# One-hots of a lookup unit: one comparison of two repeated operands in place of two comparisons with a scalar

## What was changed

Both rows of a unit are compared by one instruction over 2 x 256 elements. The ids are repeated along the row axis and the two row numbers along the sample axis. The buffers, the semaphores and the order stay as they are.

```diff
-                k, part = divmod(u, UNITS_PER_TABLE)
                 if u % UNITS_PER_PART == 0:
 
                     dve.wait_ge(ids_ready[u // UNITS_PER_PART], (c + 1) * 16)
 
                 dve.wait_ge(unit_free, c * N_UNITS + u + 1)
-                table_ids = ids_all[u // UNITS_PER_PART][0:LOOKUP_PARTS, k % TABLES_PER_PART, :]
-                for r in range(UNIT_ROWS):
-                    row = part * UNIT_ROWS + r
-                    last = nc.vector.tensor_scalar(one_hot[u % UNIT_RING][:, r, :], table_ids,
-                                                   row_number[0:LOOKUP_PARTS, row:row + 1], None, ALU.is_equal)
-                last.then_inc(unit_ready, 1)
+                k, row = u // UNITS_PER_TABLE % TABLES_PER_PART, u % UNITS_PER_TABLE * UNIT_ROWS
+                shape = [LOOKUP_PARTS, UNIT_ROWS, CHUNK]
+                table_ids = ids_all[u // UNITS_PER_PART][0:LOOKUP_PARTS, k:k + 1, :].to_broadcast(shape)
+                table_rows = row_number[0:LOOKUP_PARTS, row:row + UNIT_ROWS].unsqueeze(2).to_broadcast(shape)
+                nc.vector.tensor_tensor(one_hot[u % UNIT_RING][:, :, :], table_ids, table_rows, ALU.is_equal
+                                        ).then_inc(unit_ready, 1)
```

## The program it belongs to

```python
e = jnp.stack([tbl_0[ids[:, 0]], ..., tbl_26[ids[:, 26]]], axis=1)     # 2048 x 27 x 128
dot_products = jnp.einsum('bnd,bmd->bnm', e, e)
r, c = np.tril_indices(27, k=-1)
z = dot_products[:, c, r]
h = jnp.concatenate([z, dense_ctx], axis=1)                            # 2048 x 367
h = jnp.maximum(h @ W_top1 + b_top1, 0.0)                              # 512
h = jnp.maximum(h @ W_top2 + b_top2, 0.0)                              # 256
y = h @ W_top3
```

## Baseline

| | |
|---|---|
| median of three runs | 539.97 us |
| the three runs | 544.18, 532.40, 539.97 us |
| the profiled execution's own time | 536.18 us |
| its span | 534.4 us |
| TensorE matmul busy | 412.5 us (77%) |
| VectorE busy | 254.1 us (48%) |
| GpSimd busy | 299.4 us (56%) |
| ScalarE busy | 143.1 us (27%) |

### Its profile

One profiled execution on the slowest core, in us unless ns is written; L12 is line 12 of the kernel. 1 busy time (PEld: TensorE's weight loads), 2 busy tenths in 40 slices (PEclk: granted clock), 3 DMA queues, 4 the chain that ended last, 5 costly groups with the idle time before them and its releaser, 6 DMA issues.

```text
span 534.4 us, 9199 instructions
## 1 busy us (share of the span) xinstructions
PE 412.5 (77%) x3024; PEld 385.1 (72%) x3024; DVE 254.1 (48%) x751; ACT 143.1 (27%) x318; POOL 299.4 (56%) x279
## 2 busy tenths in 40 slices
PE   3547895883977986797868986599875969799867
PEld 2447894873877976787867976598775968698845
DVE  4458972551634555434644555334653346453300
ACT  2333231220222321242222321233221322133313
POOL 6755375685772576656565576646665465654000
PEclk9758997995786998999797998989796997879989
DMA  8965415241163213442162412432161421532220
GB/s 193 246 167 149 105 36 128 66 112 44 32 151 54 79 46 78 110 77 72 34 146 46 95 49 76 107 72 71 36 138 40 78 71 34 143 60 63 30 55 0
DMA packets 69933, 45.29 MB, mean 85 GB/s; under 512 B 54855, under 2 KB 58311, under 8 KB 69912
## 3 DMA queue, kind: packets, MB, share of 16 engines
q1 hardware_dynamic: 59577, 26.86, 22.1%
q0 software_dynamic: 8704, 17.84, 13.5%
q10 hardware_dynamic: 1630, 0.31, 0.4%
HBM read 39.02 MB, written 5.98 MB: 84 GB/s over the span
## 4 chain that ended last, share of the span: by engine, by line
PE 62%; another core or an unknown queue 14%; issue 11%; DVE 7%; DMA 3%; ACT 2%; POOL 1%; ACTq 0%; DVEq 0%; POOLq 0%; SPq 0%
PE lookup_ps L490 27%; PE gram_ps L507 18%; PE layer_ps L524 6%; PE layer_ps L536 5%; PE gather_ps L475 5%; DVE one_hot L735 5%; PE layer_ps L544 1%; DMA rows<-tbl,index 1%; DVE table_lo L742 1%; DMA gram_dram<-gram 1%; DVE gram L280 1%; ACT gram L280 1%; POOL rows L445 1%; ACT z_hi L612 0%
## 5 line engine op out<-in xcount | busy, mean ns | idle before, releaser
L445 POOL DMA_INDIRECT rows<-tbl,index x272 | 298.6, 1098 | 189.9 <-issue 73.2
L735 DVE TENSOR_SCALAR one_hot<-ids_all,row_number 125x256 fp32r<-125x256 int32 x648 | 199.0, 366 | 187.7 <-PE lookup_ps L490 94.4
L490 PE MATMUL lookup_ps<-one_hot,table_hi 125*128 125x256 f32 x640 | 197.5, 334 | 64.3 <-DVE one_hot L735 33.1
L490 PEld LDWEIGHTS lookup_ps<-one_hot,table_hi 125*128 125x128 f32 x640 | 135.6, 212 | 77.0 <-issue 51.8
L490 PE MATMUL lookup_ps<-one_hot,table_lo 125*128 125x256 f32 x640 | 176.5, 301 | 1.6 <-issue 1.5
L507 PE MATMUL gram_ps<-emb 128*108 128x108 f32 x1024 | 134.3, 281 | 44.0 <-issue 21.2
L507 PEld LDWEIGHTS gram_ps<-emb 128*108 128x108 f32 x1024 | 123.7, 194 | 47.3 <-issue 21.8
L490 PEld LDWEIGHTS lookup_ps<-one_hot,table_lo 125*128 125x128 f32 x640 | 135.7, 212 | 3.1 <-issue 2.9
L598 ACT ACTIVATE emb<-gather_ps 128x384 f32<-128x384 f32 (+1 forms) x80 | 42.7, 534 | 92.2 <-remote 52.2
L280 DVE COPY gram<-gram_ps 108x432 f32<-108x432 f32 x64 | 38.5, 602 | 52.7 <-remote 35.5
L280 ACT COPY gram<-gram_ps 108x432 f32<-108x432 f32 x64 | 33.1, 518 | 106.1 <-PE gram_ps L507 65.7
(11 more groups left out here) (36 smaller groups left out, 116.5 us busy)
## 6 DMA issues: line engine op xcount, KB each, us to landing
ids_all<-lookup_ids SPq DMA_DIRECT2D x44, 256.0 KB
gram_dram<-gram SPq DMA_DIRECT2D x62, 91.1 KB
emb<-tbl SPq DMA_DIRECT2D x10, 448.0 KB
rows<-tbl,index POOLq DMA_INDIRECT x272
z<-gram_dram SPq DMA_DIRECT2D x14, 117.0 KB
z<-gram_dram SPq DMA_DIRECT2D x7, 104.0 KB
emb<-w SPq DMA_DIRECT2D x3, 192.0 KB
emb<-tbl SPq DMA_DIRECT2D x10, 52.0 KB
```

The lines of the kernel that those rows point to most:

```text
L445: pool.indirect_dma_start(rows[g][:, j * DIM:(j + 1) * DIM], None, tables[f], bass.IndirectOffsetOnAxis(index[p][:, h, f:f + 1], 0)).then_ ...
L490: last = nc.tensor.matmul(lookup_ps[k % LOOKUP_BANKS], table[:, k, row, :], one_hot[u % UNIT_RING][:, r, :], start=(row == 0 and table is ...
L735: last = nc.vector.tensor_scalar(one_hot[u % UNIT_RING][:, r, :], table_ids, row_number[0:LOOKUP_PARTS, row:row + 1], None, ALU.is_equal)
```

## A guess before measuring

The prediction took TensorE to set the pace, with VectorE serving it. On the chain, 44 comparison units at 0.08 us each added 3.5 us, giving 544 us, range 534 to 558.

## Timing with the edit

Faster: a run takes 1.5% less time than it did.

The changed kernel took 530.43 us (median of ten runs, 523.67 to 542.79) against 538.98 us for the kernel before in the same runs (532.40 to 545.70). The ratio is 0.985 with an interval of 0.978 to 0.992, so the change made the kernel faster by about 1.5%. A ratio called trimmed leaves out the slow runs, those more than 1.5% above the fastest of their kernel; this one is trimmed, and over all ten runs of each kernel it is 0.984 (0.977 to 1.000). The profiled execution after took 528.28 us, with a span of 526.5 us against 534.4. The mean granted clock of TensorE, as a share of full speed, was 0.887 in it against 0.882, and TensorE's busy time rose from 412.5 to 416.2 us, so the gain is not one of the clock.

What follows compares the result with a forecast made beforehand.

Steps and rivals of the forecast that it cites:

- The cost of one comparison: On VectorE, the new two-tensor comparison ends 0.69 us after its start and holds the engine for about 0.59 us.
- The price of the change by itself: On the chain that ended last, 44 units whose ends come later, at 0.08 us each: 3.5 us.
- the rest of the chain stays as it is: In the forecast's sum, only the comparisons, 5% of 534 us on the chain, change: about 27 us, or 44 units.
- Halving the number of instructions saves nothing that a row shows: On VectorE, turning 648 comparisons into 324 brings no saving that a profile row shows.
- the sum: Comparisons on the chain, about 27 us or 44 units, at 0.08 us each add 3.5 us, so 544 us.
- The most likely outcome by the forecast: Whole kernel's time within 2% of before: chance 0.67, against 0.06 for faster and 0.27 for slower by over 2%.

## Afterwards

### Why the prediction was wrong

**The main cause.** The kernel got faster because TensorE stands idle less while GpSimd issues its gathers. In those stretches TensorE's semaphore increments reach the other engines up to 11 us after the matmul's recorded end; VectorE and ScalarE wait for them, and TensorE for VectorE and ScalarE. TensorE's idle time fell from 121.9 to 110.3 us in the two profiled executions, while its busy time rose from 412.5 to 416.2 us: together the 7.9 us by which the span fell. The part of the idle time with late releases outstanding fell from 89.4 to 72.8 us; other ways to match releases with their matmuls give a fall of 10 to 20 us. That this gain takes the gathers is shown by runs that issue 80 of the 272 and leave the other gathered tables at zero: there no increment was over 0.4 us late, the old comparisons took 394.14 us and the new ones 395.45 us, so the change costs 0.3%. How a change to VectorE's comparisons shortens these idle times is not shown.

**The cost of one comparison: right.** The forecast was 0.69 us from start to end and about 0.59 us from start to start; the trace has 0.689 and 0.60 us (four in 2.40 us).

**The price of the change by itself: right in kind.** The forecast put the 5% of the chain that is comparisons at 44 units, 0.08 us each, 3.5 us. With few gathers the price is 1.3 us. With all of them it cannot be told apart: TensorE's idle time outside the late stretches rose by 5.0 us as first matched, and by another matching fell by 1.5.

**The step that failed: that the rest of the chain stays as it is.** "Halving the number of instructions saves nothing that a row shows" was true of the rows chosen, and the sum took it as nothing. The sum moved the units on the chain and left the rest of 540 us in place, so it came to 544 us with a lower end of 534; the measured time was 530.43. The chain before, on a kernel that runs on one core:

```profile
PE 62%; another core or an unknown queue 14%; issue 11%; DVE 7%; DMA 3%; ACT 2%; POOL 1%; ACTq 0%; DVEq 0%; POOLq 0%; SPq 0%
```

The 14% "another core or an unknown queue" and 11% "issue" were not asked about. With 80 gathers, where no increment is late, the first is gone and the second at 2%, which points to the late increments for most of both. They fell to 9% and 8% with the change, and they move when VectorE's stream of instructions changes at all (21% and 5% with two two-tensor comparisons per unit, 6% and 13% with the old comparisons and a small fill between them). The range was too narrow for a kernel with a quarter of its chain unexplained. The most likely outcome by the forecast, within 2% of the time before, did come, but from a gain that the forecast did not have: that part was luck.

**How touchy it is.** Changes to the comparisons that leave the rest of the kernel's work alone moved the time both ways: two two-tensor comparisons per unit 552.94 us against 533.33, the old comparisons with a fill of 8 elements between them 520.77 against 533.33, with two such fills 534.24 against 538.75, and the change with a fill 512.01 against 533.51.

**What stays open.** Not shown is by what path the form of the comparisons sets how much of the lateness TensorE has to sit out. Two theories were tried and do not hold alone. Fewer instructions: a fill between the old comparisons adds 324 instructions and the kernel gets faster by about 2%. Long hold-offs of GpSimd (issues of a gather that last through an unbroken run of VectorE instructions): their excess fell from 31.5 to 18.9 us with the change, but with none left the times still differ (ratios to before of 0.976 for the old comparisons with one fill, 0.992 with two, 0.960 for the change with a fill). Nor is it shown why TensorE's increments are late, and whether it is the issuing of the gathers or their transfers that makes them so.

### What to carry to other kernels

Waits that the profile puts down to "remote" or "issue" on a single core are a question to be settled before a sum is made: compare the recorded end of the releasing instruction with the start of the one that waited, and where they lie microseconds apart, the durations of the waiting engine's instructions are not what its time is made of. Where GpSimd issues gathers throughout, a change to VectorE's instructions should be priced with a range of some per cent either way (here the ratios went from 0.960 to 1.037), and its own cost measured with the gathers thinned out. A small fill between long runs of VectorE instructions is a cheap thing to try there: here it gave about 2% on the old comparisons and brought the new ones to 0.960 of before, but two fills gave back half or more of it.

### What the runs showed of the hardware that was not expected

- TensorE's increments were over 1 us late 174 times of the 491 that could be paired in the kernel before, at most 11.4 us as paired; with 80 gathers in place of 272, never over 0.4 us. VectorE's and ScalarE's increments were about 0.01 us late in the same execution. Counted without pairing, VectorE stood idle before its comparisons for 123.7 us after the matmul that frees the buffer had ended by the record; with 80 gathers, for 0.3 us.
- Thinning the gathers from 272 to 80 took the kernel from 533.51 to 394.14 us, although GpSimd was busy for only 56% of the span before. Of the 142.0 us between the profiled spans, 92.6 are TensorE's idle time and 49.4 its busy time, at a mean granted clock of 0.983 against 0.882. The thinned kernel also multiplies many zeros; what raised the clock was not tested.
- An unbroken run of VectorE instructions can hold off an issue of GpSimd: one took 5.20 us in a run of 18 comparisons with a scalar, and one 14.33 us in a run of two-tensor comparisons and subtractions, in place of 0.945. With one fill of 0.07 us in each unit, no issue took over 1 us more than usual.
- The comparison with a scalar took 344 ns for 256 elements and 485 ns for 512 (medians), 0.55 ns an element, the two-tensor one 418 and 689 ns, 1.06 ns an element. (The Trainium skill, page "VectorE: DVE Perf Modes", section "The perf-mode tier table", gives fp32 from SBUF the double rate with a scalar and the single rate with two tensors; the trace agrees, for ids of int32.)
